# Splitting the maxima on VectorE instead of GpSimd in a windowed attention, and casting x two steps earlier

## The edit

The five operations of `inner_split` leave GpSimd's program. VectorE does the split in `inner_join`, directly behind the joining, in four operations (the last subtraction and negation are one `scalar_tensor_tensor`), and TensorE's transposes `m0` and `m1` wait for VectorE. ScalarE's cast of x stands at step 3 and no longer at step 5. The registers of `i_r2` and the semaphore `iG_m` go.

```diff
@@ -216,7 +216,7 @@
     i_ss, i_rn = [[col(112 + 16 * k + 8 * j, 8) for j in range(2)] for k in range(2)]
     i_mxp = [[col(144 + 16 * p + 8 * k, 8) for k in range(2)] for p in range(2)]
     i_mx = [col(176 + 8 * p, 8) for p in range(2)]
-    i_rden, i_r1, i_r2 = col(192, 4), col(196, 4), col(200, 4)
+    i_rden, i_r1 = col(192, 4), col(196, 4)
     f_st = [col(400 + 12 * p, 12) for p in range(2)]
     f_mv = [col(424 + 2 * p, 2) for p in range(2)]
     f_std, f_rstd, f_nmr = [[col(428 + 2 * k + p) for p in range(2)] for k in range(3)]
@@ -253,7 +253,7 @@
 
     iV_z, iV_T, iV_s, iV_m, iV_o, iV_ss, iV_x = [sem("iV_" + n) for n in ("z", "T", "s", "m", "o", "ss", "x")]
     iA_xb, iA_T, iA_pj, iA_sq, iA_e = [sem("iA_" + n) for n in ("xb", "T", "pj", "sq", "e")]
-    iG_ab, iG_k, iG_q, iG_m = [sem("iG_" + n) for n in ("ab", "k", "q", "m")]
+    iG_ab, iG_k, iG_q = [sem("iG_" + n) for n in ("ab", "k", "q")]
     iP_T, iP_pj, iP_s, iP_x, iP_av = [sem("iP_" + n) for n in ("T", "pj", "s", "x", "av")]
 
     fV_z, fV_var, fV_nr, fV_ln, fV_T, fV_gg, fV_x = [
@@ -494,19 +494,6 @@
             pool.tensor_tensor(per_head(B.h[j], 8), per_head(B.t[0], 8), spread(i_rn[j], 8), ALU.mult)._wait_ge(
                 G_self, own.n).then_inc((iG_k, iG_q)[j], 1)
 
-        def inner_split(e, hf):
-            mx = bass.AP(cols, i_mx[e % 2].offset + 4 * hf, [[cols.ap().ap[0][0], 128], [1, 2], [2, 2]])
-            r1, r2 = [c.rearrange("p (a b) -> p a b", a=2) for c in (i_r1, i_r2)]
-
-            def part(r):
-                return bass.AP(nm[hf], 6 * hf + r, [[128, 128], [64, 2], [3, 2]])
-            pool.wait_ge(iV_m, 2 * e + hf + 1)
-            own.mark(pool.tensor_scalar(part(0), mx, -1.0, 1.0, ALU.mult, ALU.mult))
-            own.mark(pool.tensor_tensor(r1, mx, part(0), ALU.add)._wait_ge(G_self, own.n))
-            own.mark(pool.tensor_scalar(part(1), r1, -1.0, 1.0, ALU.mult, ALU.mult)._wait_ge(G_self, own.n))
-            own.mark(pool.tensor_tensor(r2, r1, part(1), ALU.add)._wait_ge(G_self, own.n))
-            pool.tensor_scalar(part(2), r2, -1.0, 1.0, ALU.mult, ALU.mult)._wait_ge(G_self, own.n).then_inc(iG_m, 1)
-
         def inner(l):
             L, B = l * NT, IB[l]
             for it in ITS:
@@ -520,16 +507,12 @@
                         pool.wait_ge(iG_ab, e + 1)
                     if p == 2 and ok(it + 2):
                         rope(0, e)
-                    if p == 3 and ok(it):
-                        inner_split(L + it, 1)
                     if p == 3 and ok(it + 2):
                         inner_normal(0, e)
                     if p == 4 and ok(it + 2):
                         rope(1, e)
                     if p == 6 and ok(it + 2):
                         inner_normal(1, e)
-                    if p == 7 and ok(it + 1):
-                        inner_split(L + it + 1, 0)
 
         def load_second(l):
             load(w2, f"w2_{l}", HID, D, D_w2)
@@ -704,7 +687,7 @@
             if n:
                 pe.wait_ge(*it_done[it_seq[n - 1]])
             if k in ("m0", "m1"):
-                pe.wait_ge(iG_m, 2 * e + 1 + (k == "m1"))
+                pe.wait_ge(iV_m, 2 * e + 1 + (k == "m1"))
                 pe.transpose(tbf[:, 0:128], nm[k == "m1"][:], id16[:]).then_inc(iP_T, 1)
                 return
             if k == "xT":
@@ -1024,7 +1007,7 @@
                         inner_exponent(L + t, u)
                     if p in (2, 4) and ok(it + 2):
                         inner_square(p // 2 - 1, L + it + 2)
-                    if p == 5 and ok(it + 3):
+                    if p == 3 and ok(it + 3):
                         act.activation(B.xb[:], xt(it + 3), AF.Identity)._wait_ge(
                             *((A_nx, it + 4) if l == 0 else (fV_x, 2 * NT))).then_inc(iA_xb, 1)
 
@@ -1194,7 +1177,18 @@
                 ins = dve.tensor_tensor(out, a, b, ALU.max)
             else:
                 ins = dve.tensor_copy(out, a)
-            ins._wait_ge(iV_s, group_end(e, hf) + 1).then_inc(iV_m, 1)
+            own.mark(ins._wait_ge(iV_s, group_end(e, hf) + 1))
+
+            mx = bass.AP(cols, out.offset, [[cols.ap().ap[0][0], 128], [1, 2], [2, 2]])
+            r1 = i_r1.rearrange("p (a b) -> p a b", a=2)
+
+            def part(r):
+                return bass.AP(nm[hf], 6 * hf + r, [[128, 128], [64, 2], [3, 2]])
+            own.mark(dve.tensor_scalar(part(0), mx, -1.0, 1.0, ALU.mult, ALU.mult)._wait_ge(V_self, own.n))
+            own.mark(dve.tensor_tensor(r1, mx, part(0), ALU.add)._wait_ge(V_self, own.n))
+            own.mark(dve.tensor_scalar(part(1), r1, -1.0, 1.0, ALU.mult, ALU.mult)._wait_ge(V_self, own.n))
+            dve.scalar_tensor_tensor(part(2), r1, -1.0, part(1), ALU.mult, ALU.subtract)._wait_ge(
+                V_self, own.n).then_inc(iV_m, 1)
 
         def inner_norm(e, g):
             B = IB[e // NT]
```

## The program it belongs to

```python
q, k, v = jnp.split(shift_token(x) @ wqkv, 3, axis=-1)
q = l2norm(q) * qs
k = l2norm(k) * ksc
q, k = rotary_xpos(q, k)
...
sim = jnp.einsum('bhwid,bhwjd->bhwij', bq, bk)
mask = (i < j) | (i > j + WINDOW) | (j == -1)
sim = jnp.where(mask, -jnp.finfo(sim.dtype).max, sim)
attn = jax.nn.softmax(sim, axis=-1)
out = jnp.einsum('bhwij,bhwjd->bhwid', attn, bv)
```

## Baseline

| | |
|---|---|
| median of 3 runs | 2519.39 us (2517.87 to 2618.88) |
| the profiled execution, its own time | 2517.55 us |
| its span in the profile | 2516.0 us (cores 2506.2 to 2516.0) |
| TensorE busy (matmul) | 2029.2 us, 81% |
| VectorE busy | 987.5 us, 39% |
| ScalarE busy | 848.4 us, 34% |
| GpSimd busy | 888.8 us, 35% |
| granted TensorE clock, slowest core | 0.919 |

### Profiler output for the unedited kernel

How to read it: one execution, slowest core, us unless ns; L and a number is a source line. 1 busy time by engine, 2 the same in 40 slices (tenths; PEclk the granted TensorE clock), 3 DMA queues, 4 the chain that set the end, 5 groups by cost and what they waited for, 6 DMA issues and landing times.

```text
span 2516.0 us, 38021 instructions; the slowest of 8 cores (2506.2 to 2516.0 us)
## 1 busy us (share of the span) xinstructions
PE 2029.2 (81%) x14294; PEld 987.3 (39%) x14544; DVE 987.5 (39%) x1794; ACT 848.4 (34%) x1345; POOL 888.8 (35%) x1221
## 2 busy tenths in 40 slices
PE   2799999982688885599999996788873999999930
PEld 0345555540234443344444442344441444444410
DVE  0355555551355564322322212555554223322146
ACT  1355555651345553211121103455542111211011
POOL 2556666642777772100000007777741000000000
PEclk9899999995799998699999997999995999999975
DMA  9300000007500000254124327000002452054033
GB/s 193 87 9 18 18 18 18 18 27 121 83 8 8 8 4 14 55 78 76 39 38 73 58 49 119 7 8 8 6 1 51 68 87 51 11 83 62 1 116 151
DMA packets 76958, 122.29 MB, mean 49 GB/s; under 512 B 5532, under 2 KB 55324, under 8 KB 76272
## 3 DMA queue, kind: packets, MB, share of 16 engines
q0 software_dynamic: 64432, 89.60, 20.9%
q1 hardware_dynamic: 12352, 30.25, 3.7%
HBM read 167.50 MB, written 16.78 MB: 73 GB/s over the span
## 4 chain that ended last, share of the span: by engine, by line
PE 60%; POOL 18%; DVE 8%; issue 5%; DMA 4%; ACT 4%; SPq 1%; DVEq 0%; POOLq 0%; ACTq 0%; another core or an unknown queue 0%
PE pJ L681 6%; PE pX L898 5%; PE pJ L898 5%; PE pJ L823 4%; PE pJ L883 3%; PE pX L883 3%; PE tbf L883 3%; PE pS L883 3%; PE pJ L882 3%; PE pS L882 3%; PE tr L882 3%; PE pX L882 3%; POOL cols L493 2%; POOL i_t L484 2%; POOL i_t L489 2%
## 5 line engine op out<-in xcount | busy, mean ns | idle before, releaser
L1186 DVE TENSOR_REDUCE cols<-pS 128x2 f32<-128x768 f32 (+2 forms) x232 | 185.8, 801 | 254.7 <-PE pS L752 240.8
L405 POOL DMA_DIRECT2D w1bf<-w1p x44 | 39.1, 888 | 588.7 <-PE tbf L883 514.8
L1004 ACT ACTIVATE i_pt<-pX 128x768 bf16<-128x768 f32 (+2 forms) x232 | 159.0, 685 | 234.2 <-PE pX L778 223.2
L1133 DVE TENSOR_REDUCE cols<-pS 128x2 f32<-128x768 f32 (+2 forms) x128 | 115.1, 899 | 133.4 <-PE pS L614 119.9
L1287 DVE SCALAR_TENSOR_TENSOR geglu<-pX,b1a_sb,gelu 128x512 bf16<-128x512 f32 x88 | 62.0, 747 | 260.7 <-PE pX L883 260.7
L898 PE MATMUL pJ<-w2bf,geglu 128*128 128x512 bf16 (+1 forms) x686 | 158.0, 380 | 3.8 <-DVE x_sb L1295 2.2
L898 PE MATMUL pX<-w2bf,geglu 128*128 128x512 bf16 (+1 forms) x688 | 158.5, 380 | 1.0
L883 PE MATMUL pJ<-ln2T,w1bf 128*128 128x512 bf16 x352 | 138.0, 392 | 5.0 <-ACT ln2T L1047 4.2
L1060 ACT ACTIVATE gelu<-pS,b1g_sb 128x512 f32<-128x512 f32 (+1 forms) x88 | 55.6, 683 | 243.0 <-PE pS L883 243.0
L882 PE MATMUL pJ<-ln2T,w1bf 128*128 128x512 bf16 x336 | 131.7, 392 | 4.3 <-DVE ln2T L1275 4.3
L883 PE MATMUL pX<-ln2T,w1bf 128*128 128x512 bf16 x352 | 133.4, 379 | 0.7
(11 more groups left out here) (207 smaller groups left out, 4174.4 us busy)
## 6 DMA issues: line engine op xcount, KB each, us to landing
w1bf<-w1p POOLq DMA_DIRECT2D x40, 1024.0 KB, 8.5
w2bf<-w POOLq DMA_DIRECT2D x2, 5376.0 KB, 50.9
x_scratch<-x_sb SPq DMA_DIRECT2D x16, 512.0 KB, 2.6
x1b<-x_scratch SPq DMA_DIRECT2D x4, 2048.0 KB, 9.3
out<-x_sb POOLq DMA_DIRECT2D x4, 2048.0 KB, 10.1
h2B<-x_sb POOLq DMA_DIRECT2D x32, 254.0 KB, 2.7
i_wqkv<-wqkv POOLq DMA_DIRECT2D x2, 3072.0 KB, 25.8
x_sb<-x SPq DMA_DIRECT2D x1, 4096.0 KB, 61.2
```

The source lines that it names most:

```text
L1004: act.activation(bass.AP(IB[e // NT].pt[n % 3], 0, [[768, 128], [384, 2], [1, w]]), bass.AP(pX, 0, [[1024, 128], [512, 2], [1, w]]), AF.Ex ...
L1133: dve.tensor_reduce(o_mx[t % 2][:, 2 * pr:2 * pr + 2], bass.AP(pS, 0, [[1024, 128], [512, 2], [1, n]]), AX.X, ALU.max)._wait_ge(oP_s, 8 * ...
L1186: dve.tensor_reduce(i_mxp[e % 2][u % 2][:, u // 2 * 2:u // 2 * 2 + 2], bass.AP(pS, 0, [[1024, 128], [512, 2], [1, w]]), AX.X, ALU.max)._wa ...
```

## Expected

No engine was taken as full in a tile of some 21.7 us; TensorE's waits gave a ceiling of 106 us. Half was expected: near 1.5 us a tile, 32 tiles, 48 us, so 2472 us, range 2438 to 2508.

## Timing with the edit

The kernel now needs 2.2% less time.

The changed kernel takes 2462.82 us (median of 4 runs, 2458.85 to 2464.44), against 2519.39 us. The ratio is 0.9776 with a 95% interval of 0.9753 to 0.9800: 2.2% faster. Some executions of a kernel on eight cores are disturbed, with one die at a lower clock; the ratios in this text, and the medians of the experiments, leave them out.

A forecast was written before the change was run, and what follows sets the result against it.

The forecast's parts named there:

- the two terms of its sum: Inner attention: split taken off GpSimd and earlier cast of x, together near 1.5 us a tile, 48 us over 32 tiles.
- a ceiling of 106 us: Inner attention: TensorE's waits for GpSimd's split, 83.6 us, plus those for ScalarE's cast of x, 22 us; half expected.
- The forecast's cast term: At TensorE's transpose of x: the earlier cast gives about 0.9 us a tile, less a little on its new place.
- The term that was too small: At the maxima's transposes: about 0.8 us from each group's split, most of the second's given back later.
- the other miss: At the start of a layer: GpSimd's freed time was left at nothing.
- VectorE's split of the second group held by GpSimd's rope operations: Inner attention: its parts held until about 857.5, against a transpose at 858.50; perhaps 0.8 us gained of 1.65.
- The first group's split: Inner attention: not held by GpSimd's operations; about 0.8 us gained.
- Giving part of the gain back in later maxima: Most of the second group's 0.8 us returns in later maxima and the copy of the transpose behind the cast.
- The strongest way to a slower kernel: All eight new VectorE operations held about 1.17 us; VectorE's 12.7 us a tile become 22, kernel 2550 us; slower 0.06.

## Afterwards

### Why the prediction was off

**Measured.** The kernel took 2462.82 us, 2.2% less. The forecast was 2472 us, in a range of 2438 to 2508 us that holds the time, but with a change within 2% as the likeliest outcome (0.51, against 0.43 for over 2% faster). That its 48 us of gain lie near the measured 57 us is luck: the two terms of its sum were far off in opposite ways.

**The main cause.** The time came from taking the split of the maxima out of GpSimd's program. With that alone the kernel takes 0.9756 of the time before (0.9734 to 0.9778), about 60 us less; with the cast of x moved alone it takes 1.0010 (0.9999 to 1.0021). Before the change each tile closed a loop through GpSimd: the rope of k, a split, two normalisations and the rope of q, and the other split, 16.1 us without a pause, and 5.5 us more until k of the next tile was there. This loop, not the sum of TensorE's waits, set the tile's 21.66 us. Behind the change TensorE gets the maxima from VectorE, and a tile takes 19.98 us.

**The step that failed: adding TensorE's waits as if each were worth its length.** The forecast took 83.6 us of waits for GpSimd's split and 22 us for the cast as a ceiling of 106 us, and half of it as the gain. Here a wait inside a loop that another engine closed was worth nothing: with the cast moved alone its wait of 7.3 us in 180 us went to nil, and the waits for the split and the maxima rose from 16.7 to 23.6 us. The forecast's cast term was about 0.9 us a tile, 29 us in all, and it measured zero, both alone and on top of the moved split (2462.8 us with it, 2461.7 us without). The forecast's 29 us also stood above the 22 us that it gave as the ceiling of this term.

**The term that was too small.** The split was to give 0.8 us for each group less what comes back, near 0.6 us a tile, 19 us in all. It gave 1.5 us a later tile with the cast left where it was (21.66 to 20.13 us), and more in the early tiles of a layer. That these would give nothing was the other miss: from the second to the tenth tile start of the first layer the time fell from 166.5 to 149.2 us, 17 of the layer's 29 us. There the window is still small and TensorE has less to do, yet before the change the third to sixth tile took 20.3 to 22.1 us, about as much as a later one, and behind it 18.1 to 18.4 us. That fits a fixed loop through GpSimd which set the pace. Part of it was GpSimd's plain load: with GpSimd repeating the split for nobody, 3.3 us of the 16.7 us a layer that these tiles gained in the mean over all cores went back.

**What held.** The forecast had VectorE's split of the second group held by GpSimd's rope operations until they end, and so it was: two of its four operations took 1.20 and 1.14 us there, against 0.17 us. The first group's split was not held. The joining was held more than before: in front of the first group's split it took 0.15 us beside GpSimd's power of 8 elements, and in a tile of the changed kernel 0.55 us, up to the end of a rope operation; its mean over 180 us rose from 0.37 to 0.53 us. Giving part of the gain back in later maxima was right as well: TensorE's wait for them rose from 1.0 to 12.4 us in the first layer. The strongest way to a slower kernel, all eight operations held until VectorE bounds the tile at 22 us, came in part. VectorE does set the tile now, but at 19.98 us. (A tile of 22 us is only 0.3 us above that of before, some 10 us in 32 tiles, so the 2550 us of this case do not follow from it.) With three of the four split operations left out the kernel took 2403.99 us, 59 us less than the changed one; a tile then took 17.82 us, and there the early cast was worth 1.1 us a tile.

**What stays open.** How much of VectorE's 59 us is the operations themselves and how much the hold, and which of the two splits carries the gain. The attempt to take the hold away by starting the rope behind the split only moved it to other operations of VectorE (0.9776 again). TensorE's granted clock also rose a little with the change, from 0.93 to 0.96 in the mean from the second to the last tile start of the first layer (core 6). TensorE's busy time there fell from 240.36 to 234.32 us at the same work, so the clock can hold 6.0 of the 27.3 us that this stretch gained at most, by this estimate.

### What to carry to other kernels

Before adding up an engine's waits, follow the chain of one tile until it closes on itself, and write down which engine works through it without a pause. A wait inside that loop can come back whole at the next one, and what counts for a small operation that another engine waits for is less its own length than where it stands in that engine's order. A helper engine that is busy a third of the time can be the one that sets the tile. When the loop is broken, look at once for the next one: here VectorE, so that the second half of the change had nothing to give until VectorE was relieved.

### What was not expected of the hardware

A short operation of VectorE is not held by every operation of GpSimd. In one tile of the changed kernel (core 1; start us, duration us) the joining waited for the end of a rope operation, and then the four split operations ran in 0.17 us each, all inside one power of 8 elements that kept GpSimd for 1.65 us:

```profile
831.13 0.55 DVE L1177 TENSOR_TENSOR cols<-cols 128x4 f32<-128x4 f32 x1
...
831.62 1.65 POOL L493 TENSOR_TENSOR cols<-cols 128x8 f32<-128x8 f32 x1
831.71 0.17 DVE L1187 TENSOR_SCALAR nm<-cols 128x4 bf16<-128x4 f32 x1
...
832.32 0.17 DVE L1190 SCALAR_TENSOR_TENSOR nm<-cols,nm 128x4 bf16<-128x4 f32 x1
```

The Trainium skill, "SBUF — State Buffer", section "Who interferes with whom", gives the shared pair to whoever starts first for the whole instruction. The rope operations of 512 elements agree with it, and this small power does not.

TensorE's granted clock fell in the kernel before, in three of the eight tiles between 760 and 940 us and for some 3 us each, from 2.4 to 1.2 GHz. A slice of 5 us shows the mean of the two (core 6; length, then busy us and instructions of PE, PEld, DVE, ACT, POOL, then the granted clock, the DMA share and GB/s):

```profile
770.00:775.00 5.00, 3.93 (x29) 1.58 (x31) 1.11 (x2) 1.45 (x4) 4.52 (x7) 0.74 0.00 0
...
880.00:885.00 5.00, 4.94 (x44) 2.37 (x46) 1.83 (x3) 1.80 (x4) 4.78 (x4) 0.66 0.00 0
```

In slices of 1 us the clock reads 0.50 from 773 to 775 us and from 882 to 885 us. Just before, TensorE had stood 1.64 and 1.65 us for GpSimd's split, until 771.07 and 880.01 us, but it stood 1.65 us until 858.50 us as well and the clock did not fall. Over 760 to 940 us the mean was 0.97 before and 0.97 with the cast moved alone, and 1.00 in the changed kernel, where TensorE waits less. The three tiles with a fall took 21.96, 22.00 and 21.76 us, the five others 21.27 to 21.94 us (21.62 us in the mean), so in the later tiles, which now take 19.98 us, the clock is a small part of the gain.
